# Where the token rows are sent to the experts' regions: all 64 sets behind the attention loop

**Trace summary.** The page is one execution under the profiler, slowest core; times in us unless marked ns, Lnnn a source line. Parts: engine busy times, 40 slices in busy tenths (PEclk is TensorE's granted clock), DMA queues, the critical chain, the costliest instruction groups (busy, mean ns, idle before and its releaser), DMA issues.

```text
span 695.7 us, 13336 instructions
## 1 busy us (share of the span) xinstructions
PE 642.1 (92%) x4150; PEld 395.3 (57%) x4150; DVE 442.3 (64%) x1207; ACT 284.7 (41%) x488; POOL 348.9 (50%) x480
## 2 busy tenths in 40 slices
PE   8999899999999999999999889999999999999920
PEld 5586334444445444444343577877777777777710
DVE  3399788877887889777845448235555555555515
ACT  2422446564665555654666331112222222222215
POOL 6495223332332323444555477734666666656645
PEclk9999999999999999999998999999999999999975
DMA  6575708070441800007200033664666766676668
GB/s 221 138 175 123 211 3 223 2 256 20 182 96 35 198 2 5 9 28 168 70 28 17 26 113 112 222 207 88 110 110 109 112 110 110 102 118 110 94 125 276
DMA packets 53091, 77.65 MB, mean 112 GB/s; under 512 B 6235, under 2 KB 47875, under 8 KB 52107
## 3 DMA queue, kind: packets, MB, share of 16 engines
q1 hardware_dynamic: 37747, 56.08, 28.7%
q0 software_dynamic: 14448, 19.31, 17.1%
q10 hardware_dynamic: 832, 1.44, 0.6%
HBM read 42.68 MB, written 33.74 MB: 110 GB/s over the span
## 4 chain that ended last, share of the span: by engine, by line
PE 77%; DVE 13%; DMA 5%; issue 2%; ACT 2%; POOL 1%; SPq 0%; ACTq 0%; DVEq 0%; POOLq 0%
PE S2P L1156 12%; PE PVP L894 11%; PE S1P L864 10%; PE S1P L1169 9%; PE S2P L885 9%; DVE NM L1259 7%; PE S2P L1094 5%; PE S1P L867 3%; PE S1P L1113 3%; DMA acc<-ATT,QS 3%; PE MIS L994 2%; PE S2P L1102 2%; PE MIS L1018 2%; DMA XT<-in_xT 1%; PE PVP L1148 1%
## 5 line engine op out<-in xcount | busy, mean ns | idle before, releaser
L1259 DVE TENSOR_REDUCE NM<-S1P 128x1 f32<-128x384 f32 (+2 forms) x352 | 203.5, 597 | 63.5 <-PE S1P L867 58.5
L682 ACT ACTIVATE ATT<-S2P 128x1024 f32<-128x1024 f32 (+1 forms) x192 | 163.6, 880 | 78.5 <-PE S2P L885 76.4
L594 POOL DMA_INDIRECT acc<-ATT,QS x79 | 122.9, 1556 | 87.6 <-DVE ATT L1605 71.8
L864 PE MATMUL S1P<-KS,QS 72*128 72x256 bf16 (+1 forms) x472 | 123.7, 305 | 5.8 <-DVE NM L1259 5.0
L572 POOL COPY VC<-VA 128x8 f32<-128x8 f32 x128 | 24.7, 193 | 200.7 <-ACT ATT L682 200.0
L1156 PE MATMUL S2P<-W,ATT 128*128 x316 | 106.5, 459 | 0.8 <-DVE ATT L1590 0.8
L885 PE MATMUL S2P<-QS,KS 75*128 75x512 bf16 (+1 forms) x352 | 101.2, 366 | 2.0 <-ACT ATT L682 1.9
L864 PEld LDWEIGHTS S1P<-KS,QS 72*128 72x128 bf16 x472 | 42.1, 98 | 95.9 <-DVE NM L1259 74.1
L894 PE MATMUL PVP<-ATT,VC 128*32 128x512 f32 (+3 forms) x1024 | 96.5, 453 | 0.1
L867 PE MATMUL S1P<-MQ,IDB 128*128 128x128 bf16 (+1 forms) x352 | 84.7, 241 | 0.0
L575 POOL TENSOR_SCALAR_AFFINE_SELECT ATT<-ATT 128x512 f32<-128x512 f32 x128 | 81.5, 637 | 0.0
(11 more groups left out here) (225 smaller groups left out, 799.4 us busy)
## 6 DMA issues: line engine op xcount, KB each, us to landing
QS<-expert_rows SPq DMA_DIRECT2D x79, 136.5 KB, 2.5
QS<-q_parts SPq DMA_DIRECT2D x21, 384.0 KB
W<-in_w SPq DMA_DIRECT2D x2, 3168.0 KB, 13.0
W<-acc SPq DMA_DIRECT2D x16, 256.0 KB, 5.6
q_parts<-W SPq DMA_DIRECT2D x12, 256.0 KB, 6.1
QS<-in_w SPq DMA_DIRECT2D x1, 2816.0 KB
expert_rows<-PADX SPq DMA_DIRECT2D x17, 136.5 KB, 2.4
k_parts<-W SPq DMA_DIRECT2D x24, 96.0 KB, 7.3
```

The source lines that it names most:

```text
L594: nc.gpsimd.indirect_dma_start(acc[n % 2], bass.IndirectOffsetOnAxis(XS[n % BUFS][:, D:D + 1].bitcast(U32), 0), YS[n % 4], None, compute_o ...
L682: nc.scalar.activation(dst, src, ACT.Exp, scale=SCALE).then_inc(exp_done, 1)
L864: nc.tensor.matmul(dst[:, h, :], qs[0:ROWS, slot, h0 + h, q * P:(q + 1) * P], KS[0:ROWS, slot, 0:w], start=(h == 0), stop=True, skip_group ...
L1259: nc.vector.tensor_reduce(NM[:, q, s % G * GH + h0:s % G * GH + h0 + nh], banks[i % len(banks)][:, 0:nh * w].rearrange("p (h k) -> p h k", ...
```

**Timings so far.**

| what | value |
|---|---|
| time, median of 3 runs | 698.08 us (696.2 to 704.05) |
| the profiled execution's own time | 697.5 us |
| its span in the profile | 695.7 us |
| TensorE (PE) busy | 642.1 us, 92% |
| GpSimd (POOL) busy | 348.9 us, 50% |
| the 64 sends, L549: busy, mean of one | 65.1 us, 1016 ns |
| issue of the first and of the last send | 291.1 and 458.3 us |
| matmuls' granted clock, mean | 0.966 |
| chain that ended last: TensorE, VectorE, DMA, GpSimd | 77%, 13%, 5%, 1% |

**Task.**

```python
def attention(x):                    # 32 heads of 8, 8 groups of keys and values, rotary positions, causal
    scores = jnp.where(causal, -jnp.inf, einsum('bhqd,bhkd->bhqk', q, k))
    ctx = einsum('bhqk,bhkd->bhqd', softmax(scores / sqrt(HD)), v)
    return ctx @ Wo

def experts(x):                      # 16 experts of inner width 176, 4 of them for each token
    weights, indices = _gate(xt, gate_w)
    combine = einsum('tk,tke->te', weights, one_hot(indices, E))
    h1 = einsum('td,eid->tei', xt, W1)
    h3 = einsum('td,eid->tei', xt, W3)
    y = einsum('tei,edi->td', silu(h1) * h3 * combine[:, :, None], W2)
    z = silu(xt @ Ws1.T) * (xt @ Ws3.T) @ Ws2.T        # the shared expert
    return y + z

x = layernorm(x + attention(x))
x = layernorm(x + experts(x))
```

**Change tried.** Before, `rows_sent(s)` says how many of the sends stand ahead of step s of the attention loop: two in each of steps 21 to 25 (one behind every second key tile) and one in each of steps 26 to 31, 16 in all, and the loop over `range(rows_sent(NB * G), TJ)` issues the other 48. After, the function and its call within the loop are gone, and all TJ = 64 sends follow the loop and the last batch's `deviation`, in the same order.

```diff
--- before.py
+++ after.py
@@ -77,11 +77,6 @@
 def s1_before(s):
 
     return min(S1_ALL, S1_TILES * LEAD + (S1_TILES * 3 // 2 * s if s < 2 else S1_TILES * (s + 1)))
-
-
-def rows_sent(s):
-
-    return 2 * min(5, max(0, s - 21)) + max(0, s - 26)
 
 
 S1_LAST = next(s for s in range(NB * G) if s1_before(s) == S1_ALL)
@@ -577,12 +572,9 @@
                                             pattern=[[0, GH], [1, P]], channel_multiplier=-1).then_inc(sel_done, 1)
                     if kt == 3 and (b and g == 2 or s == NB * G - 2):
                         deviation(b - 1 if g == 2 else HALF)
-                    i = rows_sent(s) + (kt // 2 if s < S1_LAST else 0)
-                    if (kt % 2 if s < S1_LAST else kt == 3) and i < rows_sent(s + 1):
-                        send_row(i)
 
             deviation(TAIL)
-            for i in range(rows_sent(NB * G), TJ):
+            for i in range(TJ):
                 send_row(i)
 
             pool.wait_ge(res_out, 16 * NB)
```

**Outcome.** New time over old: 1.0254, so slower.

| | before | after |
|---|---|---|
| time, median of 4 runs each | 697.3 us | 714.67 us |
| ratio, 95% interval | | 1.0254 (1.0218 to 1.0291) |
| span of the profiled execution | 695.7 us | 715.5 us |
| TensorE busy | 642.1 us | 640.9 us |
| the 64 sends: busy | 65.1 us | 63.8 us |

The change made the kernel 17.4 us slower by the medians, and by its interval between 15 and 20 us. The prediction, 719.1 us with a range of 715.5 to 722.5, had the direction and the main mechanism, but not the size of the slack, and its range lies just above the measured time. The profiled execution after took 717.25 us and is the slowest of its four, so the two spans differ by more than the medians, 19.8 us.

A forecast was written before the change was run, and what follows sets the result against it. The expert loop, paced by TensorE, starts at the later of two ends: all 64 sends landed, or the shared expert done. 698.1 + 19.5 (sends less slack) - 0.7 (loop) + 2.2 (clock) = 719.1 us, range 715.5 to 722.5.

The forecast's parts named there:

- the slack: Before the first expert tile: the sends could end at most about 1 us later without delaying TensorE; about 0.8 us taken.
- The pace and the number of the added sends: Behind the attention loop: sixteen more sends, back to back at one each 1.27 us, add 20.3 us.
- The clock: First 4 to 6 us of the expert loop: TensorE at 1.2 GHz after idling loses 2 to 3 us; 2.2 taken.
- What the attention loop gives back: Attention loop without its sends: little comes back, as most sends hide there; 0.7 us, 2 at most.
- The way to the other side: Loop sends delay selections about 1 us each, the 0.30 us gap vanishes behind it: 693 us; faster by over 1% 0.02.

**Why the kernel became slower, and why by less than predicted.**

The main cause: the expert loop may begin only when all 64 sends have landed, and GpSimd issues them one each 1.27 us; with 64 instead of 48 of them behind the attention loop, TensorE stood idle for 17.99 us ahead of its first expert tile, where it had waited 0.86 us. Sixteen more sends to a tensor that nothing reads, put ahead of the last real ones into the kernel before, made the same loss (715.94 us against 714.67, with the loop's sends left where they were). Put behind the last real send, they left the stretch from the first tile to the end at 228.9 us, though GpSimd's first add came at 482.04 instead of 475.35 us. That kernel was still 2.9 us slower than before by the ratio; in its profile all but 0.2 us of the delay up to the first tile had arisen before the added sends began, from a cause that stays open.

Step by step:

- **The pace and the number of the added sends** (16 x 1.27 = 20.3 us): right. The last send is issued 21.1 us later than before, and 0.9 us of that is the shift by which the whole stage of this profiled execution, the shared expert's last output too, came later.
- **The slack, put at 0.8 us**: wrong, and this is the step that failed. It was 3.1 us, of two parts. First, the tile had landed well before TensorE asked for it: from the first load's issue to the first transpose were 3.61 us before (463.27 to 466.88), but 2.18 us after (482.69 to 484.87), where TensorE truly waits for it; that is 1.4 us. The prediction took the time from the shared expert's last output to the first transpose (466.06 to 466.88) for the slack of the sends, instead of asking when the tile was there: a load lands 2.1 us after its issue, which the trace of before showed. Second, the last send's way to the first load wasn't a constant: 4.99 us before, 3.29 us after, 1.7 us less. Before, it was issued while three stores of 512 KB, the shared expert's output, filled the DMA engines (share 0.89 to 0.99); behind the longer row of sends those stores were long done. With only those stores moved behind the first tile loads in the kernel before, the gap was 3.28 us. The Trainium skill says on its page "DMA: Bandwidth & Descriptors", in "Latency and other measured facts", that the fixed cost of a DMA is mostly the way to the target memory and back, and less when HBM is lightly loaded; the 3.28 us with 94 to 135 GB/s moved in the windows around it, and the 4.99 us with 286 to 334 GB/s, agree in direction, though these runs don't tell a busy DMA queue from a busy memory.
- **The same slack at another size of the change**: with 8 sends moved instead of 16, the first tile came 7.0 us later relative to the loop's end, which is 8 x 1.265 = 10.1 less 3.1; for 16 it is 17.0 us, where 16 x 1.265 = 20.2 less 3.1 gives 17.1. With 0.8 us of slack it would have been 9.3 and 19.4.
- **The clock, put at 2.2 us**: right in kind, a little large. The granted clock was 0.50 for the first 4 us of the expert loop and the stretch behind the first tile took 1.8 us more. With TensorE kept busy by 39 matmuls of no use until the tile landed, the clock stayed at 1.00 and that stretch was 1.6 us shorter than in the change, in one profile of each; in the time itself, 714.22 us, this doesn't show beyond the spread. The Trainium skill's page "TensorE: Matmul & The Clock Gate", in "Part 1: The HAM clock gate (the "warmup" mystery)", names 1.2 GHz as the state after idleness and 2.4 GHz as that of a busy engine; the 0.50 and 1.00 of these windows agree.
- **What the attention loop gives back, put at 0.7 us**: not seen. From 285 to 366 us GpSimd was busy 27.59 us instead of 40.77, and TensorE 77.57 us in both; the work that it began at 365.70 us before it began at 365.79 us after. GpSimd had room for the sends there. At the very end of the loop the profiles of seven kernels, with and without sends in it, lie up to 4.5 us apart (393.08 to 397.61 us), so half a microsecond can't be read there.
- **The way to the other side (the sends hold up the loop, and run faster behind it)**: neither was seen. The gap of 0.30 us between sends stayed, and the loop stood where it had at 366 us.

With 3.1 us of slack in place of 0.8 and the other terms as predicted, the sum would have been 698.1 + 17.2 - 0.7 + 2.2 = 716.8 us, within the range. Of the last 2.1 us to the measured 714.67, 0.8 are that the median of before itself came out at 697.3 in four runs and not at 698.1. The rest isn't attributed; it is less than the interval of the ratio, 5 us wide, can tell. The spans of the two profiled executions close on their own: 20.2 for the sends, less 3.1, plus 1.8 for the clock, plus 0.9 by which the stage began later, make 19.8 us.

**What to carry to other kernels.**

Where work is moved onto the path that another engine waits for, as the sends were here, its price is its own issue time less the slack, and the slack has to be taken from what each waiter needs (issue plus landing), not from the distance between two events. A landing time read in one place need not hold in another (4.99 and 3.29 us here): ask what else fills the DMA engines at that moment, and whether the change moves the transfer out of it. Work that gates a later stage is cheap in a loop whose engine has room for it: between 285 and 366 us GpSimd was busy 27.59 us without the sends and 40.77 with them, and TensorE's 77.57 us didn't change.

**What the runs showed of the hardware.**

An indirect DMA's landing depended on its neighbours: from the issue of a send of 128 rows (of 1,092 bytes each) to the next engine's first load behind it were 3.27 to 3.29 us in six kernels, where the large stores were long done or came later, and 4.99 and 5.20 us in the two where three stores of 512 KB were being written at that moment (in the second of the two the 16 added sends followed as well); moving these stores alone took the 4.99 to 3.28. And 7.85 us without a matmul cost about as much as 18 us: with 8 sends left in the loop TensorE was idle 7.85 us, its granted clock was 0.50 in the window from 472 to 476 us, and the stretch behind its first tile took 230.4 us, beside 230.6 us in the change.
